# First attention written out image by image, and router and routed experts in one block of the program

## The chip, the cores and the metric

The kernel runs on one core of one Trainium2 chip. The metric is the time of one execution on the device in microseconds (us); lower is better. The engines are named as in the profile: PE is TensorE (PEld its weight loads), DVE is VectorE, ACT is ScalarE, POOL is GpSimd, SP is SyncE.

## What is computed

Sixteen images, each of 36 patches and 32 text tokens of width 192 (S = 68 tokens an image, T = 1088 in all), go through two layers, all in float32:

```python
h = tokens(x) joined with txt
h = h + attention0(layernorm(h))   # 12 heads of 16, rotary, causal
h = h + moe(layernorm(h))          # 16 experts, a sort of 192 per expert and token
h = h + attention1(layernorm(h))   # 16 heads of 12, positional share mixed in
h = h + routed(layernorm(h))       # 32 experts, the best 2 of each token

# attention0
q, k, v = split(x @ Wqkv); q, k = rope(q), rope(k)
att = softmax(where(causal, q @ k.T * 16 ** -0.5, -inf))
return (att @ v) @ Wproj
```

## The kernel before

The program is a row of phases: tokens, ln0, attention 0, ln1, the sorted mixture (moe), ln2, attention 1, ln3, router and routed experts. Each phase is one or more blocks; a block gives each engine its own instruction list, its queue runs in the order in which it is written, and engines wait for each other through semaphores. Between blocks all engines meet. Each call of `semaphores()` (L123) also leaves an extra small block at the end of its context in which SP clears the counts (`zero`, L130).

**Attention 0** is `attention_phase(..., 12, True)`. First it projects q and k of all images (L544, with the rotation on DVE in L782 to L788) and v (L558). Then `pipeline` (L507) steps over the images, 12 of 16 in a hardware loop. For one image: ACT copies its q and k out of the large buffer (`fetch_qk`, L638), DVE spreads k over the heads with a mask (`keys`, L723), PE makes the scores (L567, two products of 408 columns), DVE adds the causal mask, takes the maximum and subtracts it (L736, L739, L740), ACT takes the exponential (L669), DVE sums and inverts (L709, L711), PE turns the 12 squares of 68x68 (`turn`, L576), ACT copies them out of PSUM (L656), PE weighs the values (`weigh`, L594: the turned probabilities are the loaded weights, 16 value columns move), DVE normalizes the result (L760), PE turns it (L585) and ACT stores it (L664). PE's order within a step is score(i+1), turn(i), turn_y(i-1), weigh(i). When all images are done, the projection runs over 384 columns at a time (L628, L800). A product in float32 is two matmul instructions in the profile. Attention 1 is the same function with 16 heads and no rotation.

**Router and experts** (`router_moe_phase`) are three blocks. The first plans and scatters token rows into `x_slots` (18 indirect transfers on POOL, L1611). The second is a loop over blocks of 128 slots (L1656 to L1789). The third gathers two rows for each token (18 indirect transfers on POOL, L1807), adds them on DVE and writes the output.

Of the kernel before, what the change touches and what calls it, by code (L numbers as in the profile page):

```python
# [146 lines left out]
def spread(ap, shape):  # L147

    return ap.broadcast_to(shape)
# [292 lines left out]

def attention_phase(nc, name, dram, keep, heads, rope):
# [26 lines left out]
    with ExitStack() as ctx:  # L470
# [3 lines left out]
        y_all = keep["scratch"]  # L474
# [954 lines left out]
def router_moe_phase(nc, dram, keep):  # L1429
# [4 lines left out]
    with ExitStack() as ctx:  # L1434
# [9 lines left out]
        with ExitStack() as inner:  # L1444
# [27 lines left out]
                "slotted scattered planned")  # L1472
            with nc.Block() as block:  # L1473
                @block.sync
                def _(sp):
                    sp.wait_ge(planned, 1)
                    for u in range(AHEAD):
                        expert = sp.value_load(plan[0:1, u:u + 1], min_val=0, max_val=E1 - 1)
                        sp.dma_start(w[u][:, :], dram["ex_w"][bass.ds(expert, 1), :, :].rearrange(
                            "e p n -> (e p) n")).then_inc(w_in[u], 16)  # L1480

# [36 lines left out]

                @block.scalar
                def _(act):  # L1520
                    act.wait_ge(shifted, 1)
                    nc.scalar.activation(scores[:, :, :], scores[:, :, :], ACT.Exp).then_inc(exped, 1)
                    for k in range(2 * RT):
                        act.wait_ge(turned, k + 1)
                        nc.scalar.activation((x_rows, h_rows)[k // RT][:, k % RT, :], row_ps[k % 4][:, 0:D],
                                             ACT.Copy).then_inc(copied, 1)

# [74 lines left out]
                @block.gpsimd  # L1602
                def _(pool):
                    pool.wait_ge(keep["slots_cleared"], 32)

                    pool.wait_ge(slotted, 1)
                    for k in range(2):
                        for r in range(RT):
                            rows = min(P, T - r * P)
                            pool.wait_ge(copied, r + 1)  # L1610
                            pool.indirect_dma_start(  # L1611
                                x_slots, bass.IndirectOffsetOnAxis(slot[0:rows, k * RT + r:k * RT + r + 1], 0),
                                x_rows[0:rows, r, :], None).then_inc(scattered, 16)
                    pool.wait_ge(scattered, 16 * 2 * RT)

        with ExitStack() as inner:
            sb = memory(nc, inner)


            x_b = [sb(f"ex_x{u}", [P, D]) for u in range(AHEAD)]  # L1620
            x_t = [sb(f"ex_xt{u}", [H2, 2, P]) for u in range(2)]
            warm = sb("ex_warm", [P, 1])
            h1 = sb("ex_h1", [P, HC, P])
            h2 = sb("ex_h2", [P, HC, P])
            z = sb("ex_z", [BOT + 1, P])
            y_b = [sb(f"ex_y{u}", [P, D]) for u in range(2)]
            ps = [inner.enter_context(nc.psum_tensor(f"ex_ps{n}", [P, 512], F32)) for n in range(8)]

            x_in = semaphores(nc, inner, "ex", " ".join(f"x_in{u}" for u in range(AHEAD)))
            out = semaphores(nc, inner, "ex", "out0 out1")  # L1630
            ones_in, = semaphores(nc, inner, "ex", "ones")
            turned, unturned, made1, act1, made2, act2, made3, act3, made4, taken4 = semaphores(
                nc, inner, "ex", "turned unturned made1 act1 made2 act2 made3 act3 made4 taken4")
            STEPS = BLOCKS // AHEAD
            HB = HC // 2
            with nc.Block() as block:
                @block.sync
                def _(sp):
                    sp.dma_start(z[BOT:BOT + 1, :], dram["ones"][:, 0:P]).then_inc(ones_in, 16)
                    sp.wait_ge(ones_in, 16)  # L1640
                    used = sp.value_load(plan[0:1, BLOCKS:BLOCKS + 1], min_val=1, max_val=BLOCKS)
                    with sp.Fori(1, STEPS) as i:
                        for v in range(0, AHEAD, 2):
                          with sp.If(used > i * AHEAD + v):
                            for u in (v, v + 1):
                                at = i * AHEAD + u
                                expert = sp.value_load(plan[0:1, bass.ds(at, 1)], min_val=0, max_val=E1 - 1)

                                sp.wait_ge(made4, START + at)
                                sp.dma_start(w[u][:, :], dram["ex_w"][bass.ds(expert, 1), :, :].rearrange(  # L1650
                                    "e p n -> (e p) n")).then_inc(w_in[u], 16)

                @block.gpsimd
                def _(pool):
                    for u in range(AHEAD):
                        pool.dma_start(x_b[u][:, :], x_slots[u * P:(u + 1) * P, :]).then_inc(x_in[u], 16)  # L1656
                    used = pool.value_load(plan[0:1, BLOCKS:BLOCKS + 1], min_val=1, max_val=BLOCKS)
                    with pool.Fori(1, STEPS) as i:
                        for v in range(0, AHEAD, 2):
                          with pool.If(used > i * AHEAD + v):  # L1660
                            for u in (v, v + 1):
# [4 lines left out]
                    for u in range(2):  # L1666
                        pool.wait_ge(out[u], ((used + 1) >> 1) * 16 + START)
# [289 lines left out]
```

## Time and profile before

| what | value |
|---|---|
| time, median of 3 runs | 2594.26 us (2590.88 to 2596.79) |
| the profiled execution: time / span of the trace | 2595.81 us / 2594.1 us |
| mean granted TensorE clock | 0.654 of full speed |
| busy: PE / DVE / ACT / POOL | 1444.2 / 1933.5 / 1536.7 / 1049.9 us |
| attention 0, first projection to last addition | 53.84 to 235.92 us |
| router and experts, first matmul to last | 2228.99 us to the end |

The span is what the trace covers; the profiled execution took 1.7 us more. Attention 0 is 7% of the span. Durations below come from that one execution. A granted clock of 0.50 is 1.2 GHz and 1.00 is 2.4 GHz.

### The profile page before, as it was taken

Reading aid. Unit: us, or ns where it says so; the run is one execution under the profiler, and the core shown is the slowest. Engines: PE = TensorE matmul, PEld = TensorE weight load, DVE = VectorE, ACT = ScalarE, POOL = GpSimd, SP = SyncE. Lnnn points to the kernel's source line nnn. Section 1 sums busy time; section 2 is a strip of 40 time slices with the busy share of each in tenths; the row PEclk is TensorE's granted clock in tenths of the full one; section 3 lists DMA queues with packets and bytes.
Section 4 is the critical chain, followed back from the end, with each engine's and each line's share of the span. In section 5 each row is a group of like instructions: output and inputs, shape, how many; then the busy total and the mean of one; then the engine's idle time right before and its main releaser. Section 6 shows DMA issues by size and latency. Waiting matters only on the chain. (4 is left out here: it accounts for less than half of the span.)

```text
span 2594.1 us, 25683 instructions
## 1 busy us (share of the span) xinstructions
PE 1444.2 (56%) x7802; PEld 1170.7 (45%) x7802; DVE 1933.5 (75%) x2125; ACT 1536.7 (59%) x2685; POOL 1049.9 (40%) x970
## 2 busy tenths in 40 slices
PE   6898111155255255255245254354678899479994
PEld 4665000144244144244234243243677677368883
DVE  4674799999999999999999999999941476311111
ACT  1232666687787777777777777787852333134341
POOL 1100455655656656656556556656630000110002
PEclk7755555566566576576576566576655655689997
DMA  3000500011011011011011011011111000246662
GB/s 97 1 0 18 168 0 0 0 28 37 10 28 45 1 28 46 0 34 40 0 37 37 0 37 37 1 37 37 37 53 31 1 0 1 112 169 253 244 254 84
DMA packets 51118, 132.40 MB, mean 51 GB/s; under 512 B 8743, under 2 KB 31117, under 8 KB 46670
## 3 DMA queue, kind: packets, MB, share of 16 engines
q1 hardware_dynamic: 38814, 120.49, 14.2%
q0 software_dynamic: 3296, 6.69, 0.7%
q10 hardware_dynamic: 8912, 4.09, 0.6%
q8 instruction: 41, 0.67, 0.1%
q14 instruction: 55, 0.45, 0.1%
HBM read 115.18 MB, written 16.07 MB: 51 GB/s over the span
## 5 line engine op out<-in xcount | busy, mean ns | idle before, releaser
L1013 POOL TENSOR_TENSOR moe_less_by<-moe_pairs 128x384 f32<-128x384 f32 (+11 forms) x648 | 800.7, 1236 | 859.0 <-DVE moe_pairs L1405 667.9
L1398 DVE COPY_PREDICATED moe_pairs<-moe_swap,moe_pairs 128x768 f32<-128x768 int32 (+9 forms) x666 | 821.1, 1236 | 47.8 <-ACT moe_swap L1320 45.8
L1405 DVE COPY_PREDICATED moe_pairs<-moe_swap,moe_held 128x768 f32<-128x768 int32 (+14 forms) x666 | 788.8, 1187 | 22.3
L1318 ACT ACTIVATE moe_held<-moe_pairs 128x768 f32<-128x768 f32 (+16 forms) x648 | 641.9, 991 | 212.8 <-DVE moe_pairs L1405 208.8
L1320 ACT ACTIVATE moe_swap<-moe_less_by 128x384 f32<-128x384 f32 (+11 forms) x648 | 377.9, 583 | 153.0 <-POOL moe_less_by L1013 147.8
L1041 PE MATMUL moe_gate_ps<-early_gate_e,normed 97*128 97x384 f32 (+1 forms) x272 | 192.6, 862 | 453.3 <-ACT moe_picked_t L1231 317.1
L1041 PEld LDWEIGHTS moe_gate_ps<-early_gate_e,normed 97*128 97x128 f32 (+1 forms) x272 | 78.5, 317 | 515.5 <-issue 369.4
L1095 PE MATMUL moe_total_ps<-moe_product,moe_expert_w 96*96 96x128 f32 (+1 forms) x1152 | 181.1, 327 | 71.1 <-POOL moe_product L985 71.1
L1078 PEld LDWEIGHTS moe_mlp_ps<-moe_picked_t,moe_expert_w 96*96 96x96 f32 x1088 | 201.7, 242 | 39.7 <-issue 39.4
L1078 PE MATMUL moe_mlp_ps<-moe_picked_t,moe_expert_w 96*96 96x128 f32 (+1 forms) x1088 | 208.9, 362 | 2.2 <-ACT moe_picked_t L1231 2.2
L1095 PEld LDWEIGHTS moe_total_ps<-moe_product,moe_expert_w 96*96 96x96 f32 x1152 | 172.9, 212 | 73.1 <-POOL moe_product L985 73.1
L1611 POOL DMA_INDIRECT x_slots<-ex_x_rows,ex_slot x18 | 17.4, 966 | 338.4 <-DVEq L1473 333.2
L1744 ACT ACTIVATE ex_h<-ex_ps,ex_w 128x128 f32<-128x128 f32 x272 | 83.2, 362 | 120.0 <-PE ex_ps L1701 105.4
L1701 PE MATMUL ex_ps<-ex_h,ex_w 128*128 128x128 f32 x1088 | 133.2, 281 | 0.4
L1780 DVE TENSOR_SCALAR ex_z<-ex_ps,ex_w 64x128 f32<-64x128 f32 x34 | 11.7, 343 | 161.6 <-PE ex_ps L1711 161.6
L1701 PEld LDWEIGHTS ex_ps<-ex_h,ex_w 128*128 128x128 f32 x1088 | 127.1, 193 | 5.6 <-issue 2.9
L656 ACT ACTIVATE a_pt<-a_ps 68x408 f32<-68x408 f32 (+1 forms) x80 | 38.6, 484 | 144.6 <-PE a_ps L576 142.6
L567 PE MATMUL a_ps<-a_kh,a_qk 96*68 96x408 f32 (+1 forms) x192 | 107.9, 734 | 11.1 <-DVE a_kh L723 4.7
L594 PE MATMUL a_ps<-a_v,a_pt 68*68 68x12 f32 (+1 forms) x896 | 106.2, 270 | 10.6 <-ACT a_pt L656 10.6
L594 PEld LDWEIGHTS a_ps<-a_v,a_pt 68*68 68x68 f32 x896 | 102.9, 229 | 17.8 <-ACT a_pt L656 17.8
L1074 PE MATMUL moe_mlp_ps<-normed,early_shared_w 96*96 96x128 f32 (+1 forms) x288 | 62.6, 412 | 82.3 <-ACT moe_rows L1201 49.4
L1664 POOL DMA_DIRECT2D ex_x<-x_slots x30 | 16.1, 536 | 228.1 <-PE ex_ps L1719 228.1
(228 smaller groups left out, 2144.0 us busy)
## 6 DMA issues: line engine op xcount, KB each, us to landing
ex_w<-in_ex_w SPq DMA_DIRECT2D x34, 1764.5 KB, 10.0
moe_expert_w<-in_expert_w SPq DMA_DIRECT2D x72, 576.0 KB, 4.3
x_slots<-zeros SPq DMA_DIRECT2D x1, 4992.0 KB, 17.3
y_slots<-zeros SPq DMA_DIRECT2D x1, 4992.0 KB, 33.3
ex_x<-x_slots POOLq DMA_DIRECT2D x34, 96.0 KB, 6.7
y_slots<-ex_y ACTq DMA_DIRECT2D x34, 96.0 KB, 10.0
patches<-in_patches SPq DMA_DIRECT2D x2, 864.0 KB, 9.0
out<-ex_h_rows SPq DMA_DIRECT2D x2, 384.0 KB, 3.1
```

The lines of the kernel that those rows point to most:

```text
L567: last = nc.tensor.matmul(s_ps[bank][0:S, place * S:(place + e - a) * S], qk[u][:, m, :], k_heads[u][:, m, a:e, :], start=True, stop=True)
L594: last = nc.tensor.matmul(y_ps[0:S, h * hd:(h + 1) * hd], probs_t[u][:, h, :], v_b[u][:, h * hd:(h + 1) * hd], start=True, stop=True)
L1013: nc.gpsimd.tensor_tensor(less_by[g][:, 0:columns(t, stage)[0]], high[:, 0], low[:, 0], ALU.subtract).then_inc(compared, 1)
L1041: last = nc.tensor.matmul(bank[:, 0:2 * D], normed[0:depth, m, t * P:(t + 1) * P], gate_e[0:depth, m, 2 * k:2 * k + 2, :], start=(m == 0), ...
L1078: last = nc.tensor.matmul(out, expert_w[(t * EPAIRS + k - 1) % WB][:, h, (2 * a + j) * H2:(2 * a + j + 1) * H2], picked_t[:, (k - 1) % 2, ...
L1095: last = nc.tensor.matmul(total_ps[0:H2, m * n:(m + 1) * n], w, product[c % 2][:, j * n:(j + 1) * n], start=(k == 0 and j == 0 and m == 0) ...
L1318: nc.scalar.activation(held[g][:, :, 0:moved], low, ACT.Copy).then_inc(marked, 1)
L1320: nc.scalar.activation(swap[g][:, 0:cols], less_by[g][:, 0:cols], ACT.Relu).then_inc(flagged, 1)
L1398: last = nc.vector.copy_predicated(part_of(low, ks), mask, part_of(high, ks))
L1405: last = nc.vector.copy_predicated(part_of(high_live, ks), mask, part_of(held[g][:, :, 0:moved], ks))
L1701: last = nc.tensor.matmul(ps[2 + j // 2][:, (j % 2) * P:(j % 2 + 1) * P], w[u][:, W2_AT + k * HID + j * P:W2_AT + k * HID + (j + 1) * P], ...
L1744: nc.scalar.activation(dst[:, j, :], ps[banks + j // 2][:, (j % 2) * P:(j % 2 + 1) * P], ACT.Gelu, bias=w[u][:, bias + j:bias + j + 1]).th ...
```

## The change

1. Attention 0 no longer calls `attention_phase` but a new function, `attention_written_out`. Attention 1 still calls the old one, with its own `y_all` instead of the shared `scratch`.
   - Every image is written out, with no hardware loop and no addresses in registers.
   - Keys of four images at once are spread over the heads by ACT, one copy of 96x272 for each head with the mask as scale; DVE's L723 and the copies L638 and L643 are gone. PE reads q from the large buffer.
   - Four score banks are used as a ring, three `probs` buffers instead of two; PE works two images ahead with the scores.
   - POOL multiplies the probabilities by the inverse sums (68x816) before they are turned. DVE's L760, PE's L585 and ACT's L664 are gone.
   - Values lie in 32 columns a head, zeros behind the 16. In `weigh` they are now the loaded weights (32 columns) and the turned probabilities move (68 columns); the result comes out with the features on partitions, four heads to a group of 128 rows, at row 0, 32, 64 or 96.
   - The projection of four images runs while later images are worked on, with `Wproj` laid out to match (three products of 272 columns for each half).
   - POOL first clears the value buffer (68x6144).
2. The three blocks of router, experts and gather become one. The engines no longer meet between them; POOL itself waits for the last store before it gathers. The clearing blocks of all semaphores of the three come at the end of the program.

The core of the diff:

```diff
+def attention_written_out(nc, name, dram, keep, heads, rope):
...
+                for j in range(BATCH):
+                    pool.wait_ge(inverted if rope else part, j + 1)
+                    last = nc.gpsimd.tensor_tensor(probs[j % 3][:, :, :], probs[j % 3][:, :, :],
+                                                   spread(stat[j % 3][:, 2, :].unsqueeze(2), full), ALU.mult)
...
+                def score(j, n):
+
+                    use = j * BANKS + n
+                    pe.wait_ge(keyed, j // QB + 1)
+                    if use >= RING:
+                        pe.wait_ge(scores_taken, use - RING + 1)
...
+                def weigh(j, n):
+
+                    if n == 0:
+                        if j:
+                            pe.wait_ge(y_taken, j)
+                    pe.wait_ge(unturned, j * BANKS + n + 1)
+                    for h in range(*spans[n]):
+                        q, row = h // 4, h % 4 * ROWS
+                        last = nc.tensor.matmul(y_ps[row:row + ROWS, q * S:(q + 1) * S],
+                                                v_all[:, j, h * ROWS:(h + 1) * ROWS], probs_t[j % 2][:, h, :],
+                                                start=(h < 4), stop=(h >= heads - 4))
...
+                for i in range(BATCH):
+                    if i + 2 < BATCH:
+                        score(i + 2, 0)
+                        if rope:
+                            score(i + 2, 1)
+                    pe.wait_ge(normalized, i + 1)
+                    turn(i, 0)
+                    turn(i, 1)
...
+                    for m in range(2):
+                        if i >= QB and (i - m) % QB == 0:
+                            out(i // QB - 1, m)
...
+                exponentials(0)
+                for i in range(BATCH):
+                    if rope and i + 1 < BATCH:
+                        exponentials(i + 1)
+                    unturn(i, 0)
+                    unturn(i, 1)
...
+                    take_y(i)
+                    n, c = divmod(i - 2, QB)
+                    if i >= 2 and n + 2 < NB:
+                        keys(n + 2, c * heads // QB, (c + 1) * heads // QB)
...
-        attention_phase(nc, "a0", dram, keep, 12, True)
+        attention_written_out(nc, "a0", dram, keep, 12, True)
```

On PE, the last images of attention 0 stand so before (`a_kh` spread keys, `a_p` probabilities, `a_pt` turned ones, `a_y` the image's result, `scratch` the stored results, `a_ps` PSUM):

```order
L567 MATMUL a_ps<-a_kh,a_qk 68x408 x2
L576 MATMUL a_ps<-ident,a_p 68x68 x12
L585 MATMUL a_ps<-ident,a_y 96x68 x2
L594 MATMUL a_ps<-a_v,a_pt 68x16 x12
L576 MATMUL a_ps<-ident,a_p 68x68 x12
L585 MATMUL a_ps<-ident,a_y 96x68 x2
L594 MATMUL a_ps<-a_v,a_pt 68x16 x12
L585 MATMUL a_ps<-ident,a_y 96x68 x2
L628 MATMUL a_ps<-scratch,early_a_wproj 96x384 x8
L628 MATMUL a_ps<-scratch,early_a_wproj 96x320 x4
```

and images 3 to 5 so in the changed kernel:

```order
L580 MATMUL a_ps<-a_kh,a_qk_all 68x408 x2
L591 MATMUL a_ps<-ident,a_p 68x68 x12
L603 MATMUL a_ps<-a_pt,a_v_all 32x68 x12
L580 MATMUL a_ps<-a_kh,a_qk_all 68x408 x2
L591 MATMUL a_ps<-ident,a_p 68x68 x12
L603 MATMUL a_ps<-a_pt,a_v_all 32x68 x12
L615 MATMUL a_ps<-a_y_all,early_a_wproj 96x272 x3
L580 MATMUL a_ps<-a_kh,a_qk_all 68x408 x2
L591 MATMUL a_ps<-ident,a_p 68x68 x12
L603 MATMUL a_ps<-a_pt,a_v_all 32x68 x12
L615 MATMUL a_ps<-a_y_all,early_a_wproj 96x272 x3
```

The turn of `a_y` is gone, 68 columns move in `weigh` where 16 did, and the projection has come from the end in between the images.

On DVE, the first images of attention 0 stand so before:

```order
L723 TENSOR_TENSOR a_kh<-a_qk,early_a_hmask 96x816 x2
L736 TENSOR_TENSOR a_p<-a_ps,early_a_causal 68x408 x2
L739 TENSOR_REDUCE a_st<-a_p 68x12
L740 TENSOR_TENSOR a_p<-a_p,a_st 68x816
L709 TENSOR_REDUCE a_st<-a_p 68x12
L711 RECIPROCAL a_st<-a_st 68x12
L723 TENSOR_TENSOR a_kh<-a_qk,early_a_hmask 96x816
L736 TENSOR_TENSOR a_p<-a_ps,early_a_causal 68x408 x2
L739 TENSOR_REDUCE a_st<-a_p 68x12
L740 TENSOR_TENSOR a_p<-a_p,a_st 68x816
L760 TENSOR_TENSOR a_y<-a_ps,a_st 68x192
```

and so now (L759 is the mask, L768 and L769 maximum and subtraction, L740 and L742 sum and inverse):

```order
L759 TENSOR_TENSOR a_p<-a_ps,early_a_causal 68x408 x2
L768 TENSOR_REDUCE a_st<-a_p 68x12
L769 TENSOR_TENSOR a_p<-a_p,a_st 68x816
L759 TENSOR_TENSOR a_p<-a_ps,early_a_causal 68x408 x2
L740 TENSOR_REDUCE a_st<-a_p 68x12
L742 RECIPROCAL a_st<-a_st 68x12
L768 TENSOR_REDUCE a_st<-a_p 68x12
L769 TENSOR_TENSOR a_p<-a_p,a_st 68x816
```

Spread keys and normalization have left DVE, and the mask of the next image stands ahead of the sums of this one.

On POOL, the start of the experts stands so before:

```order
L1611 DMA x_slots<-ex_x_rows,ex_slot 6656x192 x18
L1473 UNCONDITIONAL_BRANCH
L1653 UNCONDITIONAL_BRANCH
L1656 DMA ex_x<-x_slots 128x192 x4
L1657 TENSOR_LOAD ex_plan
```

and so now:

```order
L2171 DMA x_slots<-ex_x_rows,ex_slot 6656x192 x18
L2177 DMA ex_x<-x_slots 128x192 x4
L2178 TENSOR_LOAD ex_plan
```

The branches out of one block and into the next, where all engines met and two clearing blocks ran, are gone between scatter and first load; between experts and gather it is the same with four clearing blocks.

## Rows read from the trace of the kernel before

**Rows 1.** The page: busy tenths and granted clock in 40 slices.

```profile
PE   6898111155255255255245254354678899479994
PEclk7755555566566576576576566576655655689997
```

**Rows 2.** Stretches: start:end, us, PE busy (count), granted clock, DMA share, GB/s.

```profile
56.50:59.80 3.30, 3.30 (x8) 0.50 0.01 2
59.80:86.30 26.50, 26.50 (x116) 1.00 0.00 1
...
104.00:220.00 116.00, 110.24 (x638) 0.50 0.00 0
225.26:230.20 4.94, 4.94 (x8) 0.50 0.00 0
230.20:235.40 5.20, 5.19 (x17) 0.97 0.00 0
...
2300.00:2500.00 200.00, 187.59 (x1488) 0.99 0.66 253
```

**Rows 3.** Groups by line in one image's step, 150.30 to 157.80 us.

```profile
L736 DVE TENSOR_TENSOR a_p<-a_ps,early_a_causal 68x408 f32<-68x408 f32 x2 | 1.1, 574 | 0.3 <-PE a_ps L567 0.3
L656 ACT ACTIVATE a_pt<-a_ps 68x408 f32<-68x408 f32 x2 | 1.0, 506 | 4.0 <-PE a_ps L576 4.0
L740 DVE TENSOR_TENSOR a_p<-a_p,a_st 68x816 f32<-68x816 f32 x1 | 1.0, 1004 | 0.0
...
L739 DVE TENSOR_REDUCE a_st<-a_p 68x12 f32<-68x816 f32 x1 | 1.0, 1000 | 0.0
L709 DVE TENSOR_REDUCE a_st<-a_p 68x12 f32<-68x816 f32 x1 | 1.0, 987 | 0.0
L669 ACT ACTIVATE a_p<-a_p 68x816 f32<-68x816 f32 x1 | 0.9, 882 | 1.0 <-DVE a_p L740 1.0
...
L638 ACT ACTIVATE a_qk<-a_qk_all 96x272 f32 x1 | 0.4, 412 | 0.0
...
L711 DVE RECIPROCAL a_st<-a_st 68x12 f32<-68x12 f32 x1 | 0.2, 224 | 0.0
```

**Rows 4.** Timeline: first turn, PE's step of one image, last addition.

```profile
106.70 1.57 PE L576 MATMUL a_ps<-ident,a_p 68*68 68x68 f32 x12
...
149.94 2.97 PE L567 MATMUL a_ps<-a_kh,a_qk 96*68 96x408 f32 x4
...
152.70 1.57 PE L576 MATMUL a_ps<-ident,a_p 68*68 68x68 f32 x12
...
154.86 2.90 PE L594 MATMUL a_ps<-a_v,a_pt 68*68 68x16 f32 x24 [0.37 <-ACT a_pt L656]
...
157.60 2.97 PE L567 MATMUL a_ps<-a_kh,a_qk 96*68 96x408 f32 x4
...
235.43 0.49 DVE L800 TENSOR_TENSOR hidden<-a_ps,hidden 96x320 f32<-96x320 f32 x1 [0.59 <-PE a_ps L628]
```

**Rows 5.** POOL's groups by form over the whole span.

```profile
L995 POOL TENSOR_TENSOR moe_weight<-moe_pairs 128x384 f32<-128x384 f32 x32 | 34.4, 1074 | 0.0
```

**Rows 6.** Line 788, DVE's addition beside POOL's L530: min/median/max ns.

```profile
L788 DVE TENSOR_TENSOR a_qk_all<-a_qk_all,a_rot x16: 437/439/675, 58.8 to 87.4; 96x272 f32<-96x272 f32 x16
```

**Rows 7.** The two meetings in router and experts: lines 1473, 1636, 131, timeline.

```profile
L1473 POOLq COMPARE_BRANCH  x1: 38/38/38, 2277.0 to 2277.0; - x1
...
L131 POOLq EVENT_SEMAPHORE  x4: 17/17/17, 2279.7 to 2280.2; - x4
...
2280.88 2.22 POOL L1656 DMA_DIRECT2D ex_x<-x_slots  x4 [5.22 <-POOLq L131]
...
L1636 POOLq COMPARE_BRANCH  x1: 41/41/41, 2560.3 to 2560.3; - x1
...
L131 POOLq EVENT_SEMAPHORE  x8: 17/17/17, 2564.2 to 2565.4; - x8
...
2566.25 1.01 POOL L1807 DMA_INDIRECT ex_picked<-y_slots,ex_slot  x1 [38.96 <-PEq L1801]
```

More of the change, by code:

```diff
@@ L1526, in _, with gelu, store @@
                                              ACT.Copy).then_inc(copied, 1)
+                    act.sem_inc(out[0], START)
+                    act.sem_inc(out[1], START)
+                    act.wait_ge(planned, 1)
+                    used = act.value_load(plan[0:1, BLOCKS:BLOCKS + 1], min_val=1, max_val=BLOCKS)
+                    with act.Fori(0, STEPS) as i:
+                        for v in range(0, AHEAD, 2):
+                          with act.If(used > i * AHEAD + v):
+                            def gelu(u, made, acted, banks, dst, bias):
+                                for j in range(HC):
+                                    act.wait_ge(made, (i * AHEAD + u) * HB + j // 2 + 1)
+                                    nc.scalar.activation(dst[:, j, :], ps[banks + j // 2][:, (j % 2) * P:(j % 2 + 1) * P],
+                                                         ACT.Gelu, bias=w[u][:, bias + j:bias + j + 1]
+                                                         ).then_inc(acted, 1)
+                            def store(u):
+                                act.wait_ge(taken4, START + i * AHEAD + u + 1)
+                                act.dma_start(y_slots[bass.ds((i * AHEAD + u) * P, P), :], y_b[u % 2][:, :]
+                                              ).then_inc(out[u % 2], 16)
+                            nc.scalar.activation(warm[:, :], keep["zeros"][:, 0:1], ACT.Gelu)
+                            act.wait_ge(w_in[v], i * 16 + 16)
+                            gelu(v, made1, act1, 0, h1, B1_AT)
+                            gelu(v, made2, act2, 2, h2, B2_AT)
+                            act.wait_ge(w_in[v + 1], i * 16 + 16)
+                            gelu(v + 1, made1, act1, 0, h1, B1_AT)
+                            gelu(v + 1, made2, act2, 2, h2, B2_AT)
+                            store(v)
+                            store(v + 1)
                 @block.vector
@@ L1872, in rotated, with by_quad @@
         return w.reshape(D, heads, 2, hd // 2)[:, :, ::-1, :].reshape(D, D)
+    def by_quad(w, heads):
+        hd = D // heads
+        rows = np.zeros((heads // 4, 4, 32, D), np.float32)
+        rows[:, :, 0:hd] = np.asarray(w).reshape(heads // 4, 4, hd, D)
+        return rows.reshape(heads // 4, P, D).transpose(1, 0, 2)
     a = {}
```

609 lines of the change are left out of this document (432 added, 177 removed).

## The prediction

> **What bounds the kernel now.** I read the page's slices first [rows 1]. The long middle is the sorted mixture, which the change leaves alone; attention 0 is slices 1 to 3 of 0 to 39, where the granted clock falls to 0.5 of full speed although PE is busy. So I asked for the stretches around it [rows 2]. From 104 to 220 us PE is busy 110.24 of 116 us at a clock of 0.50: the image loop is bound by PE, at 1.2 GHz. The timeline of one image shows how that is made up [rows 4]: score starts at 149.94, turn at 152.70, weigh at 154.86, the next score at 157.60. Start to start that is 2.76 us for the score, 2.16 for the turns with two short waits, 2.74 for weigh, 7.66 us an image. DVE has less: mask 1.1, maximum 1.0, subtraction 1.0, sum 1.0, inverse 0.22 us [rows 3], plus two operations that leave it.
>
> The router part is different. There nothing is short of an engine; two meetings cost time [rows 7]. POOL has seen its last scatter land at 2277.0 and issues the first load at 2280.88. It has seen the last store at 2560.3 and gathers from 2566.25.
>
> **Attention 0, up to the first turn.** The projections keep their 64 products and DVE's three operations for each pair, so I take them at the old price. The spread keys go to ACT: 12 copies of 96x272 for four images, at 0.41 us each [rows 3] about 5 us twice; ACT has nothing else to do during the projections, where it hides. Without that cover each set would cost its 5 us. POOL's clearing of 68x6144 is an operation that the trace doesn't show; it hides beside the 32 us of projections. Even at the price per column of L995 (1074 ns for 384, [rows 5]) it is 17 us, and the gate products behind it must end only before POOL's first multiplication. That multiplication is new on the way to the first turn. L995 has the nearest form, so 816 columns cost about 2.3 us. It is set against the copy and the L723 that no longer stand ahead of the first scores, so I take the first turn at 106.7 us as before [rows 4].
>
> **One image at 1.2 GHz.** Score stays 2.76. Turn is 1.57 as in its row, without the turn of y. Weigh has again 24 instructions. Before, each loaded 68 columns and moved 16, and took 2.74/24 = 0.114 us. Now each loads 32 and moves 68. The score moves 408 columns in 2.76/4 = 0.69 us, 1.69 ns a column, and its load of 68 is not seen; so 68 moving columns are 0.115 us if the load is hidden again. The other bound adds the load at the same rate, 32 x 1.69 = 0.054 us, for 0.169. I take 0.115, 2.8 us a step, because the load hid behind the moving columns in the nearest row. The wait between turn and weigh stays 0.4. That is 7.5 us for an image without projection. The projection, twelve instructions for four images, is priced from the stretch of L628 [rows 2]: 8 in 4.94 us for 384 columns, so 0.44 for 272, 5.2 us for four images, 1.3 an image; 8.8 in all. **At this clock the new order is no faster than the old 7.66.**
>
> **One image at 2.4 GHz.** PE's parts halve: 1.4 + 0.8 + 1.4, and the projection at 26.50/116 = 0.228 us each [rows 2] is 0.7; with the wait of 0.4 about 4.7 us. DVE has 4.3 us of the operations above [rows 3], some 0.25 for the waits on its own results and 0.2 for the additions of the projection (0.44 us each as L788 has for 272 columns [rows 6], two for four images): 4.8. ACT has exponential 0.88, two copies of 0.51, y about 0.4 and three key copies 1.2, 3.5 us in all [rows 3]. POOL has 2.3. So DVE becomes the bound with PE just behind, and I take 4.9 us an image.
>
> **Which clock.** All hangs on this. The rows show what PE did before its clock rose. It rose at 59.8 after 6.0 us of products of 272 columns without a gap, at 230.2 after 4.9 us of products of 384 columns, and in the experts it holds 0.99 with PE busy 187.59 of 200 us on 128 columns [rows 2]. In the old loop it did not rise in 116 us, although PE was busy 95%: there every 2.8 us of score is followed by 4.9 us of turns and of weigh with 16 moving columns. In the new loop weigh, projection and score stand together, with no short products between them, for 5.5 us and with a projection 8.2. That is nearer to the stretches that rose than to the old loop, so I expect a rise within the first images, and once it is up the loop holds it: 4.3 of 4.9 us are busy. I take three images at 1.2 GHz (22.5 us) and thirteen at 2.4 GHz (63.7 us). After the last weigh come the copy of y (0.4), two projections (12 x 0.228 = 2.7) and an addition (0.5), 3.6 us. The end is 106.7 + 22.5 + 63.7 + 3.6 = 196.5 us, against 235.9 before [rows 4]: **-39.4 us**. What is behind it shifts as a whole.
>
> **Router and experts.** The first load follows the last scatter at once: 2280.88 - 2277.0 gives -3.8 us. The gather follows the last store: 2566.25 - 2560.3, less some 0.4 for the start of the first transfer, -5.5 us. The six clearing blocks are not saved but moved behind the output. Four of them stretch from 2564.2 to 2565.4 in three gaps, 0.4 us each, and two take 0.5 from one to the next [rows 7]; six with their first meeting are 3.5 us at the end of the program, where nothing hides them: +3.5 us. Sum **-5.8 us**. If the moved blocks were free it would be -9.3; if POOL's transfers start late for another reason in the same block, -3.
>
> **Sum.** 2594.1 - 39.4 - 5.8 = 2548.9 us of span, 2550.6 for the profiled execution with its 1.7 us. The median lies 1.5 us below that execution, so I predict 2549.
>
> **Rivals.**
>
> *POOL and DVE share the way into SBUF* (0.22). The subtraction on DVE reads two operands from SBUF and starts about 1.0 us after POOL's multiplication, which runs 2.3 us. For it: DVE's L788, also two SBUF operands, takes 439 ns in the median and up to 675 while POOL works [rows 6]. Against it: the 0.24 us that it adds at most is little, and the median shows none. If the subtraction waits for the whole multiplication, DVE's image becomes 4.9 + 1.2 = 6.1, thirteen times that is +15 us: 2564. The Trainium skill says, in "SBUF — State Buffer", section "SBUF: two separate sides", that the shared pair of ports is an exclusive lock, held for the whole instruction by whichever of a GpSimd operation and a VectorE operation with two SBUF inputs starts first. The trace agrees that such a pair delays each other; that it is for the whole instruction, L788 does not bear out.
>
> *Weigh overlaps by heads* (0.12). Four heads in turn write to four groups of rows. If they ran beside each other, weigh would fall from 2.8 to perhaps 1.2 us at 1.2 GHz; nothing in the rows has such a form. The three slow images would gain 5 us, the others 0.1 or 0.2 while DVE bounds them: about 2543. The Trainium skill, "TensorEngine Tiling (Array Packing)", section "Key Properties", says that different tiles can load and multiply in parallel; no run so far shows it.
>
> *The clock stays at 1.2 GHz* (0.12). For it speak the 116 us at 0.50 with 95% busy [rows 2], and turn, still 1.6 us of short products in every image. Then four images cost 7.5, ten 8.8, two without scores 4.8, the end 5.9: 106.7 + 30 + 88 + 9.6 + 5.9 = 240.2, +4.3 us, and with the router part 2593. Every image that stays slow after the third costs 3.9 us of the gain.
>
> *Slower* (0.06). The same, and in weigh the load of 32 columns adds to the moving ones: 24 x 0.054 = 1.3 us an image more, 21 us in all: 2614. It decides only at the low clock, and from about 0.4 us an image on; at 2.4 GHz the same fault would cost 0.65 an image and the kernel would still be faster.
>
> **How the numbers follow.** The forecast has 0.48. Its own range is 2540 (one slow image, 4.7 us an image) to 2560 (clock up only at the first projections). With the first two rivals 0.82 lies within 2537 to 2572. Both clock rivals lie outside. A difference under 0.2%, 5 us, can't be told from no change. Faster 0.83: the forecast and the first two rivals, and a little of the third where the clock rises now and then. Same 0.11, slower 0.06.
>
> **What would show it.** In the changed profile: granted clock 1.00 from about the fourth image to the end of attention 0; DVE there nearly always busy with 4.3 us of work in 4.9; the subtraction still 1.0 us (more means the shared port); weigh's instructions 0.115 us apart at the low clock and about 0.06 at the high one; last addition near 196 us; 0.1 to 0.5 us between last scatter and first load, and a tail about 3.5 us longer behind the output. The prediction is wrong if the clock stays at 0.50 or swings back in each image, or if PE waits at each turn for POOL.

## The result and the profile after

The changed kernel takes 2552.37 us (median of 4 runs, 2546.94 to 2553.14); the kernel before took 2594.59 us on the same chip. The ratio is 0.9834, with a 95% interval of 0.9816 to 0.9852. It is faster by 1.7%. I had predicted 2549 us with a range of 2537 to 2572.

The profiled execution took 2546.94 us, 5.4 us less than the median, with a span of 2545.2 us. Differences between two single traces must be read with that in mind. They sit in two places. The first turn begins at 104.95 us here, but at 107.95 and 107.90 in two other kernels with the same attention 0. And from the mixture's first gate product to the router's first product it is 1969.8 us here, 1972.1 and 1969.9 in those two, and 1973.7 before; over all kernels below that leave this code alone it is 1967.8 to 1976.1. So I compare stretches, not ends.

The page of the changed kernel, its busy slices and granted clock, as in [rows 1]:

```profile
PE   6984110354454344344344354344788899489994
PEclk7876555575665675675665665675755755589997
```

Attention 0 is now slices 1 and 2. Its clock no longer sits at 0.5 but is mixed. The stretches show how, with start:end, us, PE's busy time (count), granted clock, DMA share and GB/s, as in [rows 2]:

```profile
104.95:130.29 25.34, 24.52 (x196) 0.50 0.00 1
130.29:187.65 57.36, 47.82 (x470) 0.83 0.01 1
134.50:148.10 13.60, 11.22 (x129) 1.00 0.01 2
148.10:154.90 6.80, 6.08 (x44) 0.50 0.01 2
154.90:168.60 13.70, 11.32 (x129) 1.00 0.00 0
168.60:175.40 6.80, 6.37 (x45) 0.50 0.01 2
175.40:185.70 10.30, 6.77 (x91) 1.00 0.01 2
187.65:195.24 7.59, 6.05 (x14) 0.50 0.00 0
```

The first row is five images at the low clock. Then the clock goes up at 134.5 us, behind the first projection products, and it falls three times: at 148, at 168.6 and at 185.7 us. The prediction had it rise once and hold. The timeline of PE, POOL and DVE in the low-clock images, and of the last two additions, beside [rows 4] (start, duration, engine, line, operation, count, idle time before it and what ended that):

```profile
104.95 1.57 PE L591 MATMUL a_ps<-ident,a_p 68*68 68x68 f32 x12 [3.84 <-POOL a_p L528]
...
110.90 1.57 PE L591 MATMUL a_ps<-ident,a_p 68*68 68x68 f32 x12
...
112.48 1.26 PE L603 MATMUL a_ps<-a_pt,a_v_all 68*32 68x68 f32 x24
...
112.97 1.55 POOL L528 TENSOR_TENSOR a_p<-a_p,a_st 68x816 f32<-68x816 f32 x1 [3.37 <-DVE a_st L742]
113.67 2.99 PE L580 MATMUL a_ps<-a_kh,a_qk_all 96*68 96x408 f32 x4
...
113.79 1.59 DVE L769 TENSOR_TENSOR a_p<-a_p,a_st 68x816 f32<-68x816 f32 x1
...
116.45 1.57 PE L591 MATMUL a_ps<-ident,a_p 68*68 68x68 f32 x12
...
191.17 0.44 DVE L790 TENSOR_TENSOR hidden<-a_ps,hidden 96x272 f32<-96x272 f32 x1 [7.65 <-PE a_ps L615]
...
191.75 3.01 PE L615 MATMUL a_ps<-a_y_all,early_a_wproj 128*96 128x272 f32 x6 [0.62 <-DVE hidden L790]
...
194.80 0.44 DVE L790 TENSOR_TENSOR hidden<-a_ps,hidden 96x272 f32<-96x272 f32 x1 [3.19 <-PE a_ps L615]
```

Turn to turn is 116.45 - 110.90 = 5.55 us at 1.2 GHz, where the old loop had 7.66. Score keeps 2.78, turn 1.57 and there is next to no wait; weigh takes 1.19 us to the next score, 1.13 in the images behind it, instead of the old 2.74. POOL's multiplication is 1.55 us long, and DVE's subtraction, which begins 0.82 us after it, takes 1.59 us where it took 1.00 before [rows 3]. The groups by line from 104 to 203 us show that as a rule of the loop, as in [rows 3]:

```profile
L580 PE MATMUL a_ps<-a_kh,a_qk_all 96*68 96x408 f32 x52 | 27.8, 668 | 0.2
L528 POOL TENSOR_TENSOR a_p<-a_p,a_st 68x816 f32<-68x816 f32 x16 | 24.8, 1548 | 75.5 <-DVE a_st L742 75.5
L769 DVE TENSOR_TENSOR a_p<-a_p,a_st 68x816 f32<-68x816 f32 x15 | 23.9, 1596 | 0.5
...
L591 PE MATMUL a_ps<-ident,a_p 68*68 68x68 f32 x192 | 19.3, 268 | 5.9 <-POOL a_p L528 5.5
...
L603 PE MATMUL a_ps<-a_pt,a_v_all 68*32 68x68 f32 x384 | 14.9, 275 | 8.1 <-ACT a_pt L681 7.8
```

Router and experts, beside [rows 7]: the last scatter's issue, the first load, DVE's last result, the first gather, and the last output transfer.

```profile
2229.78 0.90 POOL L2171 DMA_INDIRECT x_slots<-ex_x_rows,ex_slot  x1 [0.30 <-issue]
2232.28 2.22 POOL L2177 DMA_DIRECT2D ex_x<-x_slots  x4 [1.59 <-DMA x_slots<-ex_x_rows,ex_slot]
...
2509.60 0.36 DVE L2143 COPY ex_y<-ex_row_ps 128x192 f32<-128x192 f32 x1 [0.69 <-PE ex_row_ps L1995]
...
2512.64 1.01 POOL L2195 DMA_INDIRECT ex_picked<-y_slots,ex_slot  x1 [33.97 <-POOLq L2189]
...
2536.92 0.57 SPq L1904 DMA_DIRECT2D out<-ex_h_rows  x1
```

The meetings are gone: the load waits only for the scatter to land. Behind the last transfer there are 2545.2 - 2536.92 = 8.28 us.

### The profile page after: what moved, and what is told of

Its sections match the earlier page's. It is cut to its first block and busy times, and to the rows that moved or that the text cites. A ratio compares the mean times of both kernels' runs of the same rounds, so it can differ in the third digit from the quotient of the medians.

```text
span 2545.2 us, 25474 instructions
## 1 busy us (share of the span) xinstructions
PE 1400.4 (55%) x7794; PEld 1129.9 (44%) x7794; DVE 1919.9 (75%) x2095; ACT 1547.5 (61%) x2701; POOL 1081.2 (42%) x987
## 5 line engine op out<-in xcount | busy, mean ns | idle before, releaser
L2137 DVE TENSOR_SCALAR ex_z<-ex_row_ps,ex_w 64x128 f32<-64x128 f32 x34 | 11.7, 343 | 162.8 <-PE ex_row_ps L1987 162.8
L1507 PE MATMUL moe_mlp_ps<-moe_squares,early_m_w 96*96 96x128 f32 (+1 forms) x72 | 17.7, 427 | 161.2 <-ACT moe_squares L1649 161.2
L1368 POOL TENSOR_TENSOR moe_product<-moe_silu,moe_raised 96x256 f32<-96x256 f32 x144 | 104.8, 728 | 1.8 <-ACT moe_raised L1626 1.5
L1457 PEld LDWEIGHTS moe_mlp_ps<-normed,early_shared_w 96*96 96x96 f32 x288 | 59.3, 277 | 84.8 <-ACT moe_rows L1584 49.7
L1435 PE MATMUL moe_gate_ps<-ident,moe_picked 128*96 128x128 f32 x136 | 46.8, 344 | 77.7 <-ACT moe_picked_t L1614 64.8
L1507 PEld LDWEIGHTS moe_mlp_ps<-moe_squares,early_m_w 96*96 96x96 f32 x72 | 14.7, 276 | 164.2 <-ACT moe_squares L1649 164.2
L1624 ACT ACTIVATE moe_silu<-moe_mlp_ps 96x256 f32<-96x256 f32 (+1 forms) x154 | 55.2, 359 | 32.9 <-PE moe_mlp_ps L1461 18.1
L1977 PE MATMUL ex_small_ps<-ex_h,ex_w 128*128 128x128 f32 x544 | 71.9, 286 | 2.1 <-ACT ex_h L2028 0.4
```

The source lines that it names most:

```text
L1368: nc.gpsimd.tensor_tensor(product[c % 2][:, h * n:(h + 1) * n], silu[:, (2 * c + h) % 4, 0:n], raised[:, h, 0:n], ALU.mult).then_inc(multi ...
L1457: last = nc.tensor.matmul(out, shared_w[:, m, unit:unit + H2], normed[0:H2, m, t * P:t * P + n], start=(m == 0), stop=(m == 1))
L1624: last = nc.scalar.activation(silu[:, place, 0:n], bank[0:H2, 0:n], ACT.Silu)
L1977: last = nc.tensor.matmul(ps[2 + j // 2][:, (j % 2) * P:(j % 2 + 1) * P], w[u][:, W2_AT + k * HID + j * P:W2_AT + k * HID + (j + 1) * P], ...
```

## Experiments

All times are medians, with the ratio to the kernel before on the same chip. For attention 0 the steadier number is the stretch from the first turn to the end of the last addition. In the kernel before it is 235.9 - 106.7 = 129.2 us [rows 4], in the changed one 90.3, and the prediction had 196.5 - 106.7 = 89.8.

| kernel | us | ratio (95%) | stretch of attention 0 |
|---|---|---|---|
| changed | 2552.37 | 0.9834 (0.9816 to 0.9852) | 90.3 |
| attention part alone | 2556.36 | 0.985 (0.9835 to 0.9865) | 90.1 |
| router part alone | 2591.05 | 0.9986 (0.9977 to 0.9995) | as before |
| weigh's heads grouped | 2563.02 | 0.9879 (0.9864 to 0.9894) | 102.8 |
| all heads in one row group | 2557.74 | 0.9862 (0.9847 to 0.9877) | 98.7 |
| no multiplication | 2546.55 | 0.9806 (0.9791 to 0.9821) | 84.7 |
| multiplication in 3 parts | 2554.39 | 0.9844 (0.983 to 0.9858) | 87.8 |
| multiplication after subtraction | 2556.63 | 0.9853 (0.9841 to 0.9866) | 94.0 |
| one score product twice | 2556.21 | 0.9845 (0.9832 to 0.9858) | 90.1 |
| one clearing block | 2551.73 | 0.9832 (0.982 to 0.9845) | 90.4 |
| attention 1 written out too | 2594.17 | 0.9997 (0.9988 to 1.0006) | 90.5 |
| the same, 3 parts, one clearing | 2595.5 | 0.9993 (0.9982 to 1.0005) | 89.6 |
| the same, exponential first | 2544.37 | 0.9803 (0.9789 to 0.9816) | 91.7 |

### The two parts alone

The first kernel is the changed one with the old `router_moe_phase`, the second the kernel before with the new one.

> Attention 0 written out, router and experts in their three old blocks. Theory: the two parts are independent, and the changed kernel's trace gives the router part 3.6 us at the first load and 5.1 us at the gather, less 4.6 us behind the output, 4.1 us in all; so this kernel should take 2552.4 + 4.1 = 2556.5 us. Rival, the prediction's own terms: 5.8 us for the router part, so 2558. Second rival: attention 1 was 3.5 us shorter in the changed kernel's trace; if that came from the change of its buffers and not from chance, it must be seen here again.

> The kernel before with router and experts in one block, attention 0 as it was. Theory: 2594.6 - 4.1 = 2590.5 us, with some 3 us more between last scatter and first load gone, 5 us before the gather gone, and the time behind the last output transfer up from 3.6 to 8.3 us. Rival, the prediction's terms: 2588.8. If the clearing blocks cost nothing: 2586.

Measured: 2556.36 and 2591.05 us, 0.1 and 0.6 us from what was expected. The parts are independent and add up: 38.1 and 3.4 us apart, 41.4 in sum, 42.2 measured together. In the trace of the attention part alone, the router's three places stand so:

```profile
2236.82 0.91 POOL L1994 DMA_INDIRECT x_slots<-ex_x_rows,ex_slot  x1 [0.30 <-issue]
2242.94 2.22 POOL L2039 DMA_DIRECT2D ex_x<-x_slots  x4 [5.21 <-POOLq L131]
...
2520.49 0.36 DVE L2169 COPY ex_y<-ex_ps 128x192 f32<-128x192 f32 x1 [0.68 <-PE ex_ps L2102]
...
2528.68 1.01 POOL L2190 DMA_INDIRECT ex_picked<-y_slots,ex_slot  x1 [39.03 <-PEq L2184]
...
2552.89 0.57 SPq L2216 DMA_DIRECT2D out<-ex_h_rows  x1
```

From the last scatter to the first load it is 6.12 us, against 2.50 in one block: -3.6. From DVE's last result to the gather 8.19 against 3.04: -5.15. From the last output transfer to the end (2556.7) 3.8 against 8.3: +4.5. Together -4.3 us. Of the 3.9 us that the phases from mixture to router were shorter in the changed kernel's trace, only 1.6 are seen here with the same code (1972.1 against 1973.7), less than the 8 us by which this stretch differs between kernels with the same code, so I count them as variation.

### Is weigh cheap because four heads run side by side?

Grouped: `weigh` waits for both copies and takes the heads of one group of 32 rows one behind the other.

```diff
-                    pe.wait_ge(unturned, j * BANKS + n + 1)
-                    for h in range(*spans[n]):
+                    pe.wait_ge(unturned, (j + 1) * BANKS)
+                    by_group = [h for r in range(4) for h in range(r, heads, 4)]
+                    for h in by_group[slice(*spans[n])]:
```

> The changed kernel with the twelve products of weigh in another order: three heads of the same group of 32 rows one behind the other (0,4,8,1,5,9, ...), both halves after the second copy. Theory A, the groups of rows run beside each other: neighbours in one group can't, so nine of twelve steps queue, and weigh goes from 1.13 to between 2.0 and 2.7 us at the low clock; PE's image from 5.5 to about 6.6 us there, and the kernel to 2560 to 2570. Theory B, a product of this form is simply cheap (0.05 us an instruction), whatever its neighbour: weigh stays 1.1 to 1.2 us and the kernel takes 2552, at most 0.5 us an image more for the later start, 2560.

It took 2563.02 us. The time is in the range of theory A, but the trace says that the order is the smaller part of it:

```profile
113.83 1.56 PE L604 MATMUL a_ps<-a_pt,a_v_all 68*32 68x68 f32 x24 [0.69 <-ACT a_pt L682]
115.32 2.99 PE L580 MATMUL a_ps<-a_kh,a_qk_all 96*68 96x408 f32 x4
```

Weigh is 1.49 us from its start to the next score instead of 1.13, far less than the 2.0 that I had worked out; the wait of 0.69 for the second copy is the larger part. This decided nothing, so the next kernel puts all heads in the same rows:

```diff
-                        q, row = h // 4, h % 4 * ROWS
+                        q, row = h // 4, (h % 4 * ROWS if j == 0 else 0)
...
-                                                start=(h < 4), stop=(h >= heads - 4))
+                                                start=(h < 4 or j > 0), stop=(h >= heads - 4 or j > 0))
```

> The changed kernel, but from the second image on all twelve products of weigh write to the same group of 32 rows, each started afresh, so that heads overwrite each other's results: this computes something else, with the same number and size of instructions. Theory A, the size of weigh in the prediction (24 x 0.115 = 2.8 us at the low clock) was wrong only because four heads run side by side: without that, weigh is 2.7 to 2.8 us, PE's image at the low clock goes from 5.54 to 7.2 us, and the kernel takes 2565 to 2580. Theory B, a weigh product costs half of what the column rule gives for another reason: weigh stays below 1.6 us, as it did with the heads of a group behind each other, and the kernel below 2558.

```profile
114.41 2.90 PE L603 MATMUL a_ps<-a_pt,a_v_all 68*32 68x68 f32 x24
117.24 2.99 PE L580 MATMUL a_ps<-a_kh,a_qk_all 96*68 96x408 f32 x4
120.02 1.57 PE L591 MATMUL a_ps<-ident,a_p 68*68 68x68 f32 x12
121.66 2.90 PE L603 MATMUL a_ps<-a_pt,a_v_all 68*32 68x68 f32 x24
```

The same 24 instructions, with the same shapes, now take 117.24 - 114.41 = 2.83 us, 0.118 each, and the image, score to score, 7.24. Theory A holds for the mechanism: 0.118 us is the prediction's 0.115, and what made weigh cheap is that its heads go to different groups of rows. Each product is also started afresh here, which the changed kernel does for the first four heads only; no run separates the two. Its forecast of the time failed: 2557.74 us, only 5.4 more than the changed kernel, where I had at least 12.6. The reason is in the stretches:

```profile
143.10:194.30 51.20, 43.95 (x432) 1.00 0.01 2
```

Once up at 143.1 us, the clock stays at 1.00 for 51 us, to the last turn. There the longer weigh is hidden behind DVE, which is busy 6.70 of the 6.8 us from 150.0 to 156.8 us. What the edit costs is paid in the images at the low clock, 1.7 us each.

### What the clock is worth

The changed kernel falls back three times, the kernel with serial weigh not at all. So I made PE busier with something that costs less: the first score product of image 6 and later, made twice.

```diff
-                    for m, a, e, at, place in segments:
+                    for m, a, e, at, place in segments * (2 if n == 0 and j >= 6 else 1):
```

> The changed kernel with the first score product of image 6 and later made twice into the same bank, only to keep PE busier; nothing is left out. It costs PE 0.8 us an image at the high clock and 1.4 at the low one. Theory A, the clock falls because PE waits for DVE for a quarter of the time at the high clock: now it holds from about 134 us to the last weigh, images take 5.0 to 5.2 us, the last projection runs at the high clock (1.6 us each instead of 3.0), and attention 0 ends 4 to 6 us earlier: 2547. Theory B, the clock goes up and down whatever PE does: it falls again at 148, and the repeated products cost 1.4 us in each image at the low clock, 5 to 8 us in all: 2559.

```profile
136.60:187.80 51.20, 42.09 (x445) 1.00 0.01 2
153.60:157.00 3.40, 2.35 (x37) 1.00 0.03 5
181.00:187.80 6.80, 3.92 (x66) 1.00 0.02 4
```

The clock held for 51.2 us and fell only after the last scores, when PE was busy 3.92 of 6.8 us. So theory A holds for the clock: it follows what PE is given. The time does not follow theory A. The stretch of attention 0 is 90.1 us against 90.3, not 4 to 6 us shorter, and the median, 2556.21, is nearer to theory B's 2559. At the high clock DVE is close behind PE: it is busy 45.69 of those 51.2 us, and an image without projection takes its 4.70 us (mask to mask 169.35 to 174.05), as it does in the changed kernel (144.62 to 149.32). But in the images with a projection DVE waited for the doubled scores, 0.17 and 0.58 us in two of them. So a part of what the held clock gave was paid back for the repeated products, and no run here shows what a clock held for nothing would be worth.

PE's busy share over a long stretch says nothing of the falls: it was 11.22 of 13.6 us before the first fall and 42.09 of 51.2 where the clock held, 82% in both. What PE did just before the falls says more. In the changed kernel:

```profile
144.70:148.10 3.40, 2.04 (x30) 1.00 0.00 0
```

It is 2.04 us again in the 3.4 us before the second fall (165.2 to 168.6), with a wait of 1.36 us for ACT's copy in each. With the repeated products the waits at this place are 1.05 us or less until the scores end, and the clock held through the 2.35 us of the row at 153.6. The share alone does not order all kernels, though: the one without the multiplication (below) fell at 165.1 us after 2.33 of 3.4 us, and the one with it in three parts held through 2.25, from 163.9 us. What separates them stays open.

### The multiplication on POOL and the subtraction on DVE

Without the multiplication:

```diff
-                    last.then_inc(normalized, 1)
+                    pool.sem_inc(normalized, 1)
```

> The changed kernel without POOL's multiplication: the probabilities of attention 0 are left unnormalised, so this computes something else. Theory A, DVE's subtraction waits for POOL's running multiplication: it falls from 1.56 to 1.00 us in every image; PE's wait before the turn goes too, an image falls by 0.6 us at either clock, and the kernel takes about 2542. Theory B, the subtraction is long for another reason (PSUM, PE, its own operands): it stays near 1.6 us, and only PE's wait goes. Theory C, PE bounds all images at the low clock and its wait for POOL is hidden behind the next score: subtraction 1.00, time unchanged at 2552.

Measured 2546.55 us, with a stretch of 84.7. The subtraction is 1.00 us in all 16 images:

```profile
L768 DVE TENSOR_TENSOR a_p<-a_p,a_st 68x816 f32<-68x816 f32 x16 | 16.1, 1004 | 0.5
```

So POOL is what lengthens it. The image at the low clock stays 5.54 us, since PE had no wait there (theory C). At the high clock DVE's image without projection falls from 4.70 to 4.11 us (144.02 to 148.13), which is theory A's 0.6. Over the stretch 5.6 us are gained, less than 0.6 in every image, and the clock, which held here from 134.4 to 165.1 us, has a part in it. How do the two share? The multiplication in three parts tells:

```diff
-                    last = nc.gpsimd.tensor_tensor(probs[j % 3][:, :, :], probs[j % 3][:, :, :],
-                                                   spread(stat[j % 3][:, 2, :].unsqueeze(2), full), ALU.mult)
+                    for a in range(0, heads, 4):
+                        last = nc.gpsimd.tensor_tensor(
+                            probs[j % 3][:, a:a + 4, :], probs[j % 3][:, a:a + 4, :],
+                            spread(stat[j % 3][:, 2, a:a + 4].unsqueeze(2), [S, 4, S]), ALU.mult)
```

> The changed kernel with POOL's multiplication in three parts of four heads (68x272), everything else the same. Each part should take about 0.55 us. Theory A, an instruction of POOL and a subtraction of DVE exclude each other for the whole instruction: the subtraction that comes 0.8 us after POOL's start gets in behind the second part, at 1.1 us, so it takes 1.0 + 0.3 = 1.3 us instead of 1.56, and POOL's third part then waits for the whole subtraction and shows 1.3 to 1.5 us; POOL ends about 1 us later. The four images at the low clock stay 5.54 us; the others gain or lose less than 0.5 us: 2550 to 2558. Theory B, the two share bandwidth element by element: the subtraction stays 1.5 to 1.6 us and the three parts take 0.5 to 0.6 us each, time unchanged.

POOL's line in that kernel, with the shortest, median and longest time, and DVE's group:

```profile
L529 POOL TENSOR_TENSOR a_p<-a_p,a_st x48: 633/636/1402, 102.8 to 183.6; 68x272 f32<-68x272 f32 x48
```

```profile
L771 DVE TENSOR_TENSOR a_p<-a_p,a_st 68x816 f32<-68x816 f32 x16 | 20.2, 1263 | 0.5
```

Theory A to the numbers: the subtraction takes 1.26 us on average instead of 1.60, since it gets in behind POOL's second part, and the third part takes 1.40 instead of 0.63, since it then waits for the whole subtraction. They take turns, one instruction at a time. The Trainium skill says that in "SBUF — State Buffer", section "SBUF: two separate sides": the pair of ports that the two engines share is locked for the whole instruction by whichever starts first. These runs agree. The stretch is 87.8 us here; in the last two kernels below, which have the same three parts, it is 89.6 and 91.7 with the clock at other places, so I claim no gain. The last kernel of this group keeps the two apart by a wait:

```diff
                     pool.wait_ge(inverted if rope else part, j + 1)
+                    if rope and j + 2 <= BATCH:
+                        pool.wait_ge(shifted, min(j + 2, BATCH))
```

> The changed kernel, but POOL waits with the multiplication of an image until DVE has done the subtraction of the next one. Theory A (lock, and DVE is the bound at the high clock): the subtraction takes 1.00 us again, DVE's image falls from 5.0 to 4.4 us; but the multiplication, and the turn, come 2 us later, which PE hides since it works two images ahead. At the high clock an image gains up to 0.6 us, at the low clock nothing: 2546 to 2550, and 2 us are lost once, at the first turn. Theory B, the later turn is not hidden (PE, then ACT, then PE again is a chain of its own from turn to weigh): the loop is 0.5 to 1 us an image slower, 2560 to 2568.

The subtraction is 1.00 us again, and the stretch is 94.0 us, 3.7 longer; and ahead of the first turn PE is idle 5.81 us instead of 3.84, so attention 0 loses nearly 6 us in all. Theory B has the mechanism: the later turn is not hidden, and at 146.97 us PE waits 1.55 us for POOL before it, where the changed kernel has no such wait between its first and its last turn. Its size is below the 0.5 to 1 us an image, and the median, 2556.63, lies between the two forecasts.

### The clearing blocks

All counts of router and experts go into one list, and one block clears it:

```diff
+    made = [ctx.enter_context(nc.semaphore(f"{prefix}_{n}")) for n in names.split()]
+    to_clear.extend(made)
...
+            inner.push(lambda kind, *_: kind is None and zero(nc, to_clear) or None)
             with nc.Block() as block:
```

> The changed kernel with one clearing block for all the counts of router and experts in place of six. Theory A, the time behind the last output transfer is the blocks' meetings: of 8.28 us between that transfer's issue and the end of the span five blocks at 0.5 to 0.9 us go, 3 to 4.5 us: 2548.5. Theory B, the clears themselves take the time (one instruction for each count, about 50 of them): no more than 1 us goes, 2551.5.

```profile
2539.88 0.57 SPq L1915 DMA_DIRECT2D out<-ex_h_rows  x1
```

Behind it are 2546.6 - 2539.88 = 6.72 us instead of 8.28, so 1.56 us are gone. My count of the blocks was wrong. Each block leaves one DRAIN in POOL's queue, and behind the output the changed kernel's trace has eight, the six that moved and two that stood there before:

```profile
L131 POOLq DRAIN  x8: 34/34/47, 2540.9 to 2544.7; - x8
```

So seven blocks went, 0.22 us each, and not five. The clears stay, 42 of them, where the kernel before had 7 behind its output. With one block they stand so:

```profile
L135 SPq EVENT_SEMAPHORE_RANGE_CLEAR  x42: 25/28/35, 2543.9 to 2546.3; - x42
```

From 2543.9 us to the end of the span, 2546.6, it is 2.7 us, and 2.4 of them are the clears. Theory B is right on what takes the time, its "no more than 1 us" was too low. The median is 0.6 us lower, which can't be told from nothing.

### Attention 1 by the same function

The positional table is kept unturned (`pos` for `pos_t`), the projection's rows are laid out as those of attention 0, and

```diff
-        attention_phase(nc, "a1", dram, keep, 16, False)
+        attention_written_out(nc, "a1", dram, keep, 16, False)
```

A second kernel does that with one clearing block and three parts in attention 0:

> The changed kernel with attention 1 written out by the same function too (16 heads, the positional share added by POOL, its table kept unturned). Theory A: attention 1's image falls from 9.95 us to what DVE needs, about 8 us, its products with the positional table (5.8 us) go and most of the projection at the end (9.5 us) moves between the images: 30 to 40 us less, 2512 to 2522. Theory B, POOL becomes the bound: it has three operations of 68x1088 an image, 2.1 us each by the 1.55 us of 68x816, and with the waits between them and DVE's turns at SBUF over 9 us an image: only the 15 us outside the loop are gained, 2537.

> As the kernel with attention 1 written out too, and besides one clearing block behind the output in place of six, and POOL's multiplication of attention 0 in three parts. By the two experiments with these parts alone: 1.6 us less behind the output and up to 2 us less in attention 0, so 1.5 to 3.5 us below the kernel with attention 1 alone.

2594.17 and 2595.5 us: all that attention 0 had gained is lost again. An image of attention 1 takes 12.5 us instead of 9.95. Both forecasts of the time, 2512 to 2522 and 2537, failed. Theory B is right that POOL's three operations (6.5 us) matter, but not as a bound; the 1.5 to 3.5 us of the other two edits did not show. ACT in one image of attention 1, in the first of these kernels:

```profile
2065.43 1.13 ACT L669 ACTIVATE a_pt<-a_ps 68x408 f32<-68x408 f32 x2 [5.57 <-PE a_ps L579]
2066.46 1.10 ACT L686 ACTIVATE a_p<-a_p 68x1088 f32<-68x1088 f32 x1
```

and POOL:

```profile
2057.81 2.00 POOL L516 TENSOR_TENSOR a_p<-a_p,a_st 68x1088 f32<-68x1088 f32 x1 [5.95 <-DVE a_st L737]
2059.77 2.00 POOL L522 TENSOR_TENSOR a_pos_part<-pos,a_st 68x1088 f32<-68x1088 f32 x1
2061.92 2.47 POOL L527 TENSOR_TENSOR a_p<-a_p,a_pos_part 68x1088 f32<-68x1088 f32 x1
2070.33 2.00 POOL L516 TENSOR_TENSOR a_p<-a_p,a_st 68x1088 f32<-68x1088 f32 x1 [5.95 <-DVE a_st L737]
```

POOL is idle 5.95 us of each 12.5. ACT's queue has the next image's exponential (L686) behind the copies L669, which wait for the turn, which waits for POOL, which waits for the sums behind that exponential. That is a ring, each waiting for the next. The last kernel takes the exponential first:

```diff
-                    if rope and i + 1 < BATCH:
+                    if i + 1 < BATCH:
                         exponentials(i + 1)
                     unturn(i, 0)
                     unturn(i, 1)
                     if gated:
-                        if i + 1 < BATCH:
-                            exponentials(i + 1)
                         unturn(i, 2)
```

> As the kernel with attention 1 written out, one clearing block and the multiplication of attention 0 in three parts, but in attention 1 ACT takes the next image's exponential ahead of the copies of the turned squares, as it does in attention 0. In the last runs it stood behind the first two copies, which wait for PE's turn and so for POOL's three operations; that closed a ring of exponential, sum, 6.6 us on POOL, turn and copy, 12.5 us an image. Theory A, the ring is the cause: now POOL's 6.6 us or PE (7.3 us at the low clock, 9.3 with the projection) set the pace, 7.5 to 9.3 us an image, and the kernel takes 2525 to 2550. Theory B, POOL's own operations and its waits with DVE at SBUF are the cause: at least 11 us an image, 2570 or more.

2544.37 us, ratio 0.9803 (0.9789 to 0.9816): 51 us from one moved instruction, in the range of theory A, and faster than the kernel before and the changed one. From first turn to last weigh, 16 images of attention 1 take 140.8 us, 8.8 each, projection included:

```profile
2016.35:2157.13 140.78, 113.39 (x926) 0.61 0.00 1
```

## Why the prediction was right, and where it was not

The number was right, 3 us off, and the sum held because its errors cancelled. By its steps:

- **First turn at 106.7.** Right: 104.95 in the profiled run, 104.7 to 108 in the others with a whole multiplication. The multiplication was priced at 2.3 us from L995 and takes 1.55. The clearing (5.2 us, where 17 was the most it could be) and the key copies (5.06 us for twelve) are hidden as said.
- **Image at 1.2 GHz.** The step that failed in size is "I take 0.115, 2.8 us a step" for weigh. The 0.115 us are right (0.118 with all heads in one row group), but four heads run side by side, and weigh takes 1.13. The wait of 0.4 isn't there either. So an image is 5.54 us, not 7.5, and "at this clock the new order is no faster than the old 7.66" is wrong. It was my second rival, which had 1.2 us for weigh, and I gave it 0.12. The Trainium skill says in "TensorEngine Tiling (Array Packing)", section "Key Properties", that different tiles can load and multiply in parallel. The 1.13 against 2.83 us agrees.
- **Image at 2.4 GHz.** I took 4.9 us, with the subtraction at 1.00. It takes 1.6, because of POOL. The first rival's mechanism is real; its price of 1.2 us an image assumed a multiplication of 2.3 us, and it is 0.6. Eleven images from 130.29 to 187.65 us took 5.2 each, part of them at the low clock.
- **"Once it is up the loop holds it."** Wrong: it rose after five images, not three, and fell three times. With the serial weigh that I had assumed it does hold, for 51 us. The two errors are one: the cheaper weigh leaves PE less to do, and the clock falls for it. My price for a slow image, 3.9 us, was wrong as well: without a projection it is 5.54 us at the low clock and 4.70 at the high one, 0.8 apart. With 5.54 us for an image at the low clock, the rival with the clock at 1.2 GHz throughout was also less of a danger than I had it. Its tail of 5.9 us is 6.2 by my own prices (0.4, 12 x 0.44 and 0.5); at the low clock it measured 7.6.
- **In the sum:** five images and the rest of the loop, 22.5 + 63.7 us, were split as 32.3 for five and 53.9 for eleven; measured 25.3 and 57.4. The tail, taken at 3.6 us for the high clock, is 195.24 - 187.65 = 7.6 at the low one, with 0.62 us in which the second projection waits for the addition of the first. So -7.0, +3.5 and +4.0: +0.5 us.
- **Router.** -3.8 was -3.6, -5.5 was -5.15, and the blocks behind the output cost 4.5 instead of 3.5. The count of six moved blocks was right; what they clear came with them, 42 clears behind the output against 7. Sum -4.3 instead of -5.8; alone it measured -3.4 (1.3 to 6.0).

The forecast's own range, 2540 to 2560, held the time, but that was in part luck: weigh and the clock's rise and hold were wrong, in opposite directions, and what happened instead was partly the rivals'.

## What to carry to other kernels

When PE is bound at the low clock, first look whether small products can be put in different groups of rows: it cut a step from 2.83 to 1.13 us, more than doubling the clock would have (to 1.51 us in the kernel with one row group, 145.09 to 146.60). When work is moved from DVE to POOL, count for DVE's operations with two SBUF operands the rest of POOL's running instruction, here 0.6 us an image. And in a written-out pipeline look at each queue for an instruction that stands behind a wait it doesn't need: one such place in ACT's queue was worth 51 us, more than the whole rewriting.

## What the runs showed that I had not expected

- Two engines can take strict turns by instruction: DVE's subtraction takes 1.60 us against one multiplication of 1.55, 1.26 against three of 0.63, and 1.00 against none.
- Three heads of one row group behind each other cost 1.49 us, not the 2.0 or more that I had worked out; only with all heads in one group do they line up, 2.83. What PE does in between isn't settled.
- The granted clock depends on what PE is given in a way that its busy share over the whole stretch doesn't show: 82% before a fall, 82% where it held. In the last 3.4 us before the first two falls PE was busy only 2.04.
- A small block that clears counts costs 0.22 us behind the output, and 42 clears 2.4 us: more than the eight blocks.
